# Routing weights of a mixture of experts: spread by DMAs through DRAM instead of by a matrix product

**Trace summary.** One profiled execution on the slowest core, in us unless ns is written; L12 is line 12 of the kernel. 1 busy time (PEld: TensorE's weight loads), 2 busy tenths in 40 slices (PEclk: granted clock), 3 DMA queues, 4 the chain that ended last, 5 costly groups with the idle time before them and its releaser, 6 DMA issues.

```text
span 790.2 us, 15415 instructions
## 1 busy us (share of the span) xinstructions
PE 739.8 (94%) x5736; PEld 606.9 (77%) x5736; DVE 538.4 (68%) x1315; ACT 541.4 (69%) x1038; POOL 167.4 (21%) x208
## 2 busy tenths in 40 slices
PE   4499999999999999999999999979989999999995
PEld 2377778877887887788788778868766887778774
DVE  4456676576657657665765765666679777887665
ACT  2376687769758776975877697577836666766653
POOL 1010100100010010001001000010244457665563
PEclk9799999999999999999999999999999999999998
DMA  4905102401600240150033017000000000000000
GB/s 125 280 27 137 25 1 63 99 1 28 148 1 2 66 96 5 28 134 28 2 70 91 2 27 180 36 14 14 15 2 0 1 28 27 24 5 14 15 14 27
DMA packets 19882, 37.60 MB, mean 48 GB/s; under 512 B 3040, under 2 KB 3680, under 8 KB 19680
## 3 DMA queue, kind: packets, MB, share of 16 engines
q1 hardware_dynamic: 19808, 36.61, 17.8%
HBM read 9.34 MB, written 2.10 MB: 14 GB/s over the span
## 4 chain that ended last, share of the span: by engine, by line
PE 78%; DVE 7%; ACT 6%; issue 4%; POOL 2%; DMA 2%; SPq 1%; DVEq 0%; POOLq 0%; ACTq 0%
PE sc L325 13%; PE sc L479 9%; PE mcb L408 7%; PE ob L337 7%; PE tb L348 7%; PE tb L337 7%; PE ob L348 6%; PE mcb L402 5%; PE mab L369 3%; ACT prob L583 2%; PE ob L519 2%; PE mcb L390 2%; PE ob L516 2%; PE ob L517 2%; PE mab L373 1%
## 5 line engine op out<-in xcount | busy, mean ns | idle before, releaser
L761 DVE TENSOR_REDUCE nmax<-sc 128x1 f32<-128x1024 f32 x128 | 156.0, 1219 | 126.3 <-PE sc L325 125.9
L325 PE MATMUL sc<-kst,qst 128*128 128x512 f32 x512 | 152.3, 420 | 10.2 <-DMA qst<-parts 10.2
L583 ACT ACTIVATE prob<-sc,nmax 128x1024 f32<-128x1024 f32 x128 | 144.5, 1129 | 18.5 <-DVE nmax L761 18.5
L575 ACT COPY pt<-ob 128x512 f32<-128x512 f32 x128 | 76.2, 595 | 63.3 <-PE ob L337 62.7
L1209 POOL TENSOR_SCALAR ve<-mv 128x4 f32<-128x4 f32 x32 | 10.1, 316 | 474.8 <-DVE mv L771 238.9
L325 PEld LDWEIGHTS sc<-kst,qst 128*128 128x128 f32 x512 | 88.4, 193 | 22.1 <-DMA qst<-parts 10.4
L337 PE MATMUL ob<-ident,prob 128*128 128x128 f32 x512 | 79.7, 278 | 8.5 <-ACT att L589 4.7
L575 ACT COPY pt<-tb 128x512 f32<-128x512 f32 x128 | 75.9, 593 | 14.7 <-PE tb L337 14.7
L337 PE MATMUL tb<-ident,prob 128*128 128x128 f32 x512 | 80.0, 279 | 5.5 <-ACT pt L575 2.9
L479 PE MATMUL sc<-kst,qst 128*128 128x512 f32 x256 | 80.1, 394 | 0.0
L1240 POOL TENSOR_TENSOR qst<-pt,qst 128x512 fp32r<-128x512 f32 x47 | 61.9, 1321 | 61.0 <-ACT qst L726 60.9
(11 more groups left out here) (153 smaller groups left out, 1327.9 us busy)
## 6 DMA issues: line engine op xcount, KB each, us to landing
qst<-parts SPq DMA_DIRECT2D x64, 256.0 KB, 4.7
kst<-parts SPq DMA_DIRECT2D x64, 128.0 KB, 2.3
xn<-x_in SPq DMA_DIRECT2D x8, 256.0 KB, 2.7
out<-pt SPq DMA_DIRECT2D x8, 256.0 KB, 2.0
x<-x_in SPq DMA_DIRECT2D x3, 512.0 KB, 5.8
cw<-c_w SPq DMA_DIRECT2D x2, 515.0 KB, 5.1
tab<-tables SPq DMA_DIRECT2D x1, 1024.0 KB, 7.8
tab<-moe_w SPq DMA_DIRECT2D x2, 512.0 KB, 5.8
```

What stands on the lines that cost most here:

```text
L325: last = nc.tensor.matmul(sc[h][:, kh * HALF:(kh + 1) * HALF], qst[par][h][:, low, qt * P:(qt + 1) * P], kst[par][h][:, kh * HALF:(kh + 1) ...
L575: nc.scalar.copy(ptile(n, u // HEADS)[:, h, 4 * fill:4 * fill + 4, :], pvbank(k)[:].rearrange("p (k c) -> p k c", c=P)).then_inc(pv_draine ...
L583: nc.scalar.activation(prob[h][:], sc[h][:], ACT.Exp, bias=nmax[:, u % 4:u % 4 + 1], accum_out=rowsum[:, par, u:u + 1]).then_inc(exp_done, 1)
L761: nc.vector.tensor_reduce(nmax[:, u % 4:u % 4 + 1], sc[h][:], AX.X, ALU.max, negate=True).then_inc(max_done, 1)
```

**Old kernel.**

| what | value |
|---|---|
| median of 3 runs | 792.07 us (790.39 to 793.25) |
| profiled execution, its time and its span | 792.0 us, 790.2 us |
| busy over the span: TensorE, its weight loads, VectorE, ScalarE, GpSimd | 739.8, 606.9, 538.4, 541.4, 167.4 us |
| 572 to 600 us (28.0 us): TensorE, VectorE, ScalarE busy | 23.45, 22.43, 12.46 us |
| 600 to 625 us (25.0 us) | 24.31, 21.24, 16.44 us |
| 700 to 725 us (25.0 us) | 24.51, 20.52, 16.31 us |
| 776 to 790 us (14.0 us, the end) | 5.80, 6.36, 4.05 us |
| weighting on VectorE, from PSUM | 64 x 692 ns |
| first and last combine matmul start at | 572.6, 776.4 us |
| first transposes of `cat` start at; the copy to `combt` takes | 567.0 us; 593 ns |
| routing steps on VectorE, ns: add of the bias; 4 MAX8; 4 FIND_INDEX8 and their loads | 381; 4 x 164; 4 x 169 and 4 x 74 |
| cast of the indices; compare; sum of hits; weights; their sum | 175; 468; 608; 271; 221 |
| reciprocal; `comb`; the two parts of `cat` | 178; 225; 188 and 225 |
| finishing a tile on VectorE, ns: sum; 4 statistics; 4 aggregates | 688; 4 x 277; 4 x 155 |

**Task.**

```
x = layernorm(x + attention_and_mlp(x))      # x: 4 x 1024 x 128, two layers
x = layernorm(x + ffn(x))

def ffn(x):                                  # 4096 tokens of 128
    scores = sigmoid(xt @ gate_w.T)          # 16 experts
    _, idx = top_k(scores + gate_b, 4)
    w = take_along_axis(scores, idx)
    w = w / sum(w) * 2.5
    comb = zeros(T, 16).at[arange(T)[:, None], idx].add(w)
    for each expert e:                       # INTER = 64
        g, u = split(xt @ w13[e].T)
        y += comb[:, e:e+1] * ((silu(g) * u) @ w2[e].T)
    return y + shared expert (the same form, unweighted)
```

**Change tried.** The matmuls with `sel` are gone, and with them `sel`, `cat` and the split of the weights. The transposes take `comb` itself and give 16 rows; ScalarE copies them to `combt` (16 x 512). SyncE stores `combt` to a DRAM scratch (32 KB), waits for that store, and loads it back in 4 groups of 2 pairs; a group is two DMAs, one for each half of the partitions, whose source is broadcast over 64 partitions. Each group has a buffer `wb` in SBUF; groups 2 and 3 use the `prob` buffers of attention. `weigh` reads `wb`. Routing for the next tile is squeezed on VectorE from units 2 to 6 into units 2 to 4, and its transposes and copy move from unit 8 to unit 5 (from the first tile, units 3 to 5 and unit 6).

```diff
+            def spread_weights(g):
+
+                sp.wait_ge(m_read, 3 * (g + 1))
+                sp.dma_start(wrow[g % 2], combt[g % 2][:]).then_inc(wrow_stored, 16)
+                sp.wait_ge(wrow_stored, 16 * (g + 1))
+                for j in range(WB_GROUPS):
+                    after(sp, hx_done, PAIRS * (g - 1) + WB_GROUP * (j + 1) if g > 0 else 0)
+                    if g == 0 and j == 2:
+                        sp.wait_ge(pv_filled, t_fill(BLOCKS - 1, UNITS - 1, 1) + 1)
+                    for i in range(2):
+                        src = wrow[g % 2].rearrange("(p i) c -> i p c", i=2)[i:i + 1, WB_GROUP * j:WB_GROUP * (j + 1), :]
+                        sp.dma_start(wb[j][i * INTER:(i + 1) * INTER, :, :],
+                                     src.to_broadcast([INTER, WB_GROUP, MT])).then_inc(wb_loaded[j], 16)
...
             for g in range(MTILES):
-                if g >= 2:
-                    sp.wait_ge(z_done, g - 1)
-                sp.dma_start(xin[g % 2][:], xin_v[g // 2, g % 2]).then_inc(xin_loaded[g % 2], 16)
-                if g >= 4:
-                    store(g - 4)
-            for g in range(MTILES - 4, MTILES):
-                store(g)
+                if g + 1 < MTILES:
+                    spread_weights(g + 1)
+                if g + 4 < MTILES:
+                    load_xin(g + 4)
+                if g > 0:
+                    store(g - 1)
+            store(MTILES - 1)
...
-                    pe.wait_ge(cat_done, g + 1)
+                    pe.wait_ge(comb_done, g + 1)
                     pe.wait_ge(m_read, 3 * g + 2)
                     after(pe, f_read, g - 1)
                     for t in range(HT):
-                        last = nc.tensor.transpose(mbank[:, t * P:(t + 1) * P], cat[:, t, :].bitcast(F32), ident[:])
+                        last = nc.tensor.transpose(mbank[0:EXPERTS, t * P:(t + 1) * P], comb[:, t, :], ident[:])
...
-                after(pe, hx_done, k if k <= PAIRS * TWO_CBANKS else k - 1)
-                nc.tensor.matmul(cbank(g, p)[:], sel[:, p, :], combt[par][:], start=True, stop=True).then_inc(c_filled, 1)
...
                 for p in range(STAGES):
-                    if has_next and p == STAGES - 1:
-                        prepare(g + 1, 1 - par, 2)
...
+                    if has_next and p == (5 if has_prev else 6):
+                        prepare(g + 1, 1 - par, 2)
...
-                    if p + 1 < PAIRS:
-                        combine(g, par, p + 1)
-                    elif has_next and p == STAGES - 1:
-                        combine(g + 1, 1 - par, 0)
...
-                    prepared = (1, 2, 8) if g > 0 else (2, 3, 8)
+                    prepared = (1, 2, 5) if g > 0 else (2, 3, 6)
...
-                dve.wait_ge(c_filled, PAIRS * g + p + 1)
+                if p % WB_GROUP == 0:
+                    dve.wait_ge(wb_loaded[p // WB_GROUP], 32 * (g + 1))
                 after(dve, hxlo_done, e - 2)
-                nc.vector.tensor_tensor(hx[e % 3][:], cbank(g, p)[:], gu[s][:], ALU.mult).then_inc(hx_done, 1)
+                nc.vector.tensor_tensor(hx[e % 3][:], wb[p // WB_GROUP][:, p % WB_GROUP, :], gu[s][:], ALU.mult).then_inc(hx_done, 1)
...
-            ROUTING = [[("route", 1), ("route", 2)], [("route", 3), ("route", 4)], [("route", 5), ("route", 6)],
-                       [("route", 7), ("route", 8), ("end", 0), ("end", 1)], [("end", 2), ("end", 3)]]
+            ROUTING = [[("route", k) for k in (1, 2, 3)], [("route", k) for k in (4, 5, 6)],
+                       [("route", 7), ("route", 8), ("end", 0), ("end", 1)]]
```

More of the change, by code:

```diff
@@ L65 @@
 TAIL_AT = {0: 0, 1: 1, 4: 2, 7: 3, 8: 4, 9: 5, 10: 6, 11: 7, 12: 8, 13: 9, 14: 10, 15: 11, 16: 12, 18: 13}
-TWO_CBANKS = max(TAIL_AT) // STAGES + 1
+WB_GROUP = 2
+WB_GROUPS = PAIRS // WB_GROUP
 POOL_LOWS = MTILES * STAGES - 2
@@ L81, in o_fill, with program @@
     return BLOCK_FILLS * BLOCKS - 1 if n * TILES + t == PV_TILES - 1 else BLOCK_FILLS * n + 5 * (t + 1) + 1
-def program(nc, x_in, a_w, wo_w, c_w, tables, ident_in, sel_in, iota_in, moe_w13, moe_w2, moe_w2s, gate_wt, gate_b, out):
+def program(nc, x_in, a_w, wo_w, c_w, tables, ident_in, iota_in, moe_w13, moe_w2, moe_w2s, gate_wt, gate_b, out):
     ctx = ExitStack()
@@ L133, in program @@
         iota = sb("iota", [P, EXPERTS])
-        sel = sb("sel", [P, PAIRS, P], F32R)
-        self32 = act2[:, 0:2, :].rearrange("p a (b c) -> p (a b) c", c=P)
+        wb = [*(sb(f"wb{i}", [P, WB_GROUP, MT]) for i in range(2)),
+              *(prob[i][:].rearrange("p (k c) -> p k c", c=MT) for i in range(2))]
         xin = [xn1[:, i * HT:(i + 1) * HT, :] for i in range(2)]
@@ L145, in program @@
         wsel, wsum, winv, comb = sb("wsel", [P, HT, EXPERTS]), sb("wsum", [P, HT]), sb("winv", [P, HT]), sb("comb", [P, HT, EXPERTS])
-        cat = sb("cat", [P, HT, P], F32R)
-        combt = [sb(f"combt{i}", [P, MT], F32R) for i in range(2)]
+        combt = [sb(f"combt{i}", [EXPERTS, MT]) for i in range(2)]
+        wrow = [nc.dram_tensor(f"wrow{i}", (EXPERTS, MT), F32, kind="Internal").ap() for i in range(2)]
         spare = [pt[i][:].rearrange("p b h k c -> p (b h k c)") for i in range(2)]
@@ L194, in program @@
         m_filled, m_read, f_filled, f_read = sem("m_filled"), sem("m_read"), sem("f_filled"), sem("f_read")
-        gate_step, route_step, cat_done = sem("gate_step"), sem("route_step"), sem("cat_done")
-        cat_zeroed, score_done = sem("cat_zeroed"), sem("score_done")
+        gate_step, route_step, comb_done = sem("gate_step"), sem("route_step"), sem("comb_done")
+        score_done, wrow_stored = sem("score_done"), sem("wrow_stored")
+        wb_loaded = [sem(f"wb_loaded{i}") for i in range(WB_GROUPS)]
         nm_step, neg_done = sem("nm_step"), sem("neg_done")
         whi_done, split_done, xhi_done, xlo_done = sem("whi_done"), sem("split_done"), sem("xhi_done"), sem("xlo_done")
-        g_filled, u_filled, c_filled = sem("g_filled"), sem("u_filled"), sem("c_filled")
+        g_filled, u_filled = sem("g_filled"), sem("u_filled")
         sg_done, gu_done, hx_done = sem("sg_done"), sem("gu_done"), sem("hx_done")
@@ L231, in ptile @@
             return pt[i // 2][:, i % 2]
-        def cbank(g, p):
-            return (tb, mcb)[p % 2] if g >= TWO_CBANKS else tb
         block = ctx.enter_context(nc.Block())
@@ L264, in stack, with load_xin @@
                         sp.dma_start(dst.bitcast(F32), src.bitcast(F32)).then_inc(stacked[i % 2], 16)
+            def spread_weights(g):
[10 more added lines that the diff above has]
+                                     src.to_broadcast([INTER, WB_GROUP, MT])).then_inc(wb_loaded[j], 16)
+            def load_xin(g):
+                after(sp, z_done, g - 1)
+                sp.dma_start(xin[g % 2][:], xin_v[g // 2, g % 2]).then_inc(xin_loaded[g % 2], 16)
             def store(g):
@@ L277, in _ @@
             for dst, src in ((w13[2], moe_w13[:, 2 * SEQ:]), (w2e, moe_w2), (w2s, moe_w2s), (gwt, gate_wt), (gb, gate_b),
-                             (iota, iota_in), (self32, sel_in)):
-                sp.dma_start(dst if dst is self32 else dst[:], src).then_inc(moe_loaded, 16)
+                             (iota, iota_in)):
+                sp.dma_start(dst[:], src).then_inc(moe_loaded, 16)
             for n in range(BLOCKS):
@@ L299, in _ @@
                 sp.dma_start(w13[i], moe_w13[:, i * SEQ:(i + 1) * SEQ]).then_inc(w13_loaded, 16)
+            for g in range(4):
+                load_xin(g)
+            spread_weights(0)
             for g in range(MTILES):
-                if g >= 2:
-                    sp.wait_ge(z_done, g - 1)
-                sp.dma_start(xin[g % 2][:], xin_v[g // 2, g % 2]).then_inc(xin_loaded[g % 2], 16)
-                if g >= 4:
-                    store(g - 4)
-            for g in range(MTILES - 4, MTILES):
-                store(g)
+                if g + 1 < MTILES:
[5 more added lines that the diff above has]
+            store(MTILES - 1)
             for i in range(2):
@@ L425, in prepare @@
                     if g == 0:
-                        pe.wait_ge(moe_loaded, 16 * 7)
+                        pe.wait_ge(moe_loaded, 16 * 6)
                     pe.wait_ge(m_read, 3 * g + 1)
@@ L432, in prepare @@
                 else:
-                    if g == 0:
-                        pe.wait_ge(cat_zeroed, 1)
-                    pe.wait_ge(cat_done, g + 1)
+                    pe.wait_ge(comb_done, g + 1)
                     pe.wait_ge(m_read, 3 * g + 2)
@@ L550, in moe_tile @@
                         down(STAGES * g + p - 2)
-                    if p + 1 < PAIRS:
-                        combine(g, par, p + 1)
-                    elif has_next and p == STAGES - 1:
-                        combine(g + 1, 1 - par, 0)
             pe.wait_ge(exp_done, UNITS * BLOCKS)
             gate_up(0, 0, 0)
-            pe.wait_ge(pv_drained, t_fill(BLOCKS - 1, UNITS - 1, 1) + 1)
-            combine(0, 0, 0)
```

(26 more changed lines are left out.)

**Estimate beforehand.** The prediction took TensorE to bound the mixture stage (busy 24.5 of 25.0 us). Its terms, -14.7 - 5 + 3 + 6 + 1 = -9.7 us, gave about 782 us, with a range of 771 to 795.

**After the run.** About level: a run takes 0.43% more time than it did.

The changed kernel takes 795.36 us (median of 7 runs, 794.33 to 796.51), the kernel before 791.52 us on the same chips (7 runs, 790.39 to 793.25). The ratio is 1.0043, with a 95% interval of 1.0032 to 1.0053: slower by 0.4%, where 9.7 us less had been forecast.

The account below looks back on a forecast made before the run.

Parts of the forecast that it names:

- the cost of the weighting: VectorE's weighting in the mixture stage: claimed to keep its number and size, so no term in the sum.
- 64 combine matmuls at one step of 0.23 us: TensorE's queue in the mixture stage: removing these matmuls saves 14.7 us, nearly all on the path.
- the wait for their single bank: First two tiles and start of third: TensorE no longer waits for VectorE's weighting to free the bank; 5 us saved.
- The first weights: Start of the mixture stage: first expert product waits for a store and a load, costing some 3 us.
- The squeezed routing: Routing in three units instead of five: TensorE waits for the table, 0.8 us a tile, 6 us over seven tiles.
- The round trip through DRAM in steady state: Steady state: about 8 us of store and load barely fits into four units, about 10 us; 1 us cost.
- The rival named in the prediction: Broadcast transfers land 3 to 4 us late in seven tiles, costing some 25 us, near 800 us; slower side 0.15.

**Why the prediction was wrong.**

It forecast 782 us, a gain of 9.7 us, and a range of 771 to 795 us. The change cost 3.8 us by the medians (795.36 against 791.52 us).

**The main cause, which the prediction did not have in its sum.** The weighting multiplies the gated product of a pair of experts by the routing weights. It used to read the spread weights from PSUM and now reads them from SBUF, as it does its other input. In these traces a VectorE weighting with two SBUF inputs waits while GpSimd works on one of its 512-column subtractions, and the other way round: all 25 weightings that took over 0.8 us had started inside such a subtraction. The 64 weightings went from 692 to 1022 ns on average, 21 us more on VectorE, which became the engine that bounds the stage: 23.92 us busy out of 25, where it was 20.52. With the changed kernel's weighting put back on a PSUM operand, and everything else of the change kept, the time was 782.66 us instead of 795.36: 12.7 us. With the operand of the kernel before moved to SBUF and nothing else, it rose from 791.89 to 803.01 us. With GpSimd's subtractions cut to 16 of 512 columns, the two places of the operand gave 775.52 (SBUF) and 775.27 us (PSUM), and a weighting took 0.69 us in both.

The Trainium skill states this in "SBUF — State Buffer", section "Who interferes with whom": a VectorE instruction with two SBUF inputs contends with a GpSimd instruction that reads SBUF, one with at most one SBUF input (outside certain modes) does not, and the one that comes second waits for the other's end. The trace agrees on all three: 1.52 us for the weighting that started inside a subtraction and ended 0.54 us behind it, 0.69 us for one from PSUM in the same position, and 3.46 us for two subtractions of GpSimd that take 1.29 us each alone. By this rule the sign of the change could have been questioned from the profile before: GpSimd is busy 16.40 of 25 us there from 700 to 725 us.

**The step that failed** is the cost of the weighting. The prediction said that the weighting keeps its number and size, and put nothing for it into the sum. Number and size stayed; the memory of one operand did not, and I took the duration over from the PSUM form. It was to be 0 us and measured 21 us more of VectorE's time, 12.7 us of the kernel's. VectorE's free time (4.5 of 25 us) was read as room. The 8 weightings of a tile, each 0.33 us longer on average, take 2.6 us of the tile's 23.5; with other VectorE instructions that grew, the residual sum above all, this left 1.1 of 25 us free. The delays also reached the engine behind: ScalarE's split waited 37.7 us for the weighting in the mixture stage, where it had waited 19.8 us.

**The other terms, together.** Without the contention of the weighting, the change gives 791.89 - 782.66 = 9.2 us; the sum of the terms was 9.7. That confirms their net and not each of them. How near it comes is in part luck, as errors in single terms can cancel and the 1 us for the round trip measured nothing. They were not separated one by one:

- 64 combine matmuls at one step of 0.23 us (14.7 us) and the wait for their single bank (5 us counted): both are gone from the trace. TensorE's busy time fell by 8.5 us over the span, less than the 14.7 us. Busy time shows each such matmul as 0.39 us or more and counts overlapping ones once, so it does not measure the path; the two terms have no measurement of their own.
- The first weights were expected some 3 us late. VectorE waited 2.6 us for them, once. The first tile's output sum still starts at 613.3 us, against 613.9 before, so the delay was gone by the end of that tile.
- The squeezed routing was to cost 6 us. TensorE's matmul queue waited for the routing weights for 3.1 us, in 5 tiles, in the changed kernel, and 3.8 us, in 6 tiles, in the version that reads PSUM. With the routing squeezed in the kernel before, the time rose by 6.7 us, but there a 188 ns cast was caught behind GpSimd and took 883 ns on average, a cost that the changed kernel does not have. The exact size of the term is open.
- The round trip through DRAM in steady state (1 us counted) costs nothing that can be measured: no weighting waited for a load after the first tile, in the changed kernel or in the faster version that reads PSUM. With the broadcast loads of tiles 2 to 8 left out, the time was 795.88 us, the same.

**The rival named in the prediction,** loads that land 3 to 4 us late in each of the seven later tiles and a time near 800 us, is refuted: the only wait for a load was the one of 2.6 us in the first tile, and without the later loads the time was the same. The kernel did end slower, for another reason.

**What to carry to other kernels.**

When an operand moves from PSUM to SBUF, look at the other input and at GpSimd: if the instruction then reads SBUF twice and GpSimd is at work on SBUF data at the time, do not take its duration from the old profile. A mean above the shortest duration of the same form (1022 against 691 ns here) on VectorE, with the long ones starting inside GpSimd instructions, is how this shows in a trace. And ask what a change on TensorE does to the engine behind it: here VectorE went from 82% busy (20.52 of 25 us) to 96% (23.92), and the kernel became slower although TensorE had less to do.

**What the runs showed of the hardware that was not expected.**

- GpSimd holds up short instructions as well. A VectorE cast of 64 columns from SBUF to SBUF took 1.15 us instead of 0.19 us when it started inside a GpSimd subtraction of 1.26 us. The same section of the Trainium skill's "SBUF — State Buffer" lists casts among the operations that can take both of VectorE's port pairs and then contend, and the trace agrees that a cast can: this one ended 0.05 us behind the subtraction.
- The contention is also in the kernel before: the residual sum of the next tiles (two SBUF inputs) took 942 ns on average there. In the changed kernel its mean is 1564 ns, with 679 ns as the shortest.
- Loads that broadcast 2 KB rows from DRAM, each to 64 partitions, ran at 225 GB/s (575 to 580 us of the changed kernel). With those of the later tiles left out, the time and the length of a weighting stayed the same.
- In the changed kernel TensorE's matmul queue stood still for 2.5 us up to 592.2 us, waiting for VectorE's normalised input. Its granted clock was 1.00 until 592, then 0.50 from 593 to 596, the lower of its two levels of 1.2 and 2.4 GHz, and 1.00 again from 597; a matmul of 512 columns took 0.63 us there instead of 0.39. Before the change the wait at this place was 1.4 us and the clock stayed at 1.00. The version that reads PSUM has such a wait (2.5 us) and such a fall too (both kernels have a mean of 0.94 from 572 to 600 us), while it is 9.2 us faster than the kernel before, so the fall does not explain the loss.
